# A graph, attention and expert layer on one core: opening with keys and values ahead of the edges, the shared expert's steps written out, last waits on SP

## The chip, the cores and the metric

The kernel runs on one core of one Trainium2 chip. The metric is the device time of one execution in microseconds (us). Engines: PE (TensorE, matrix products), DVE (VectorE), ACT (ScalarE), POOL (GpSimd), SP (SyncE, which here only issues transfers). Each runs its own list of instructions in order; they meet through semaphores.

## What is computed

```python
xn = layernorm(x)                                        # 1250 nodes x 512
x = x + gnn(xn, edges) + attention(xn)
x = x + moe(layernorm(x))
# gnn: (xn + sum over 21250 edges of xn[src] into dst) @ W1 -> relu -> @ W2
# attention, 8 heads: K = elu(k) + 1, Q = elu(q) + 1, KV = K^T v; out = Q KV / (Q . sum K)
# moe: shared expert swiglu(f @ sin) @ sout, a gate that picks a group and 2 of its 4 experts,
#      swiglu(f @ ein) @ expert_out[e] weighted by the gate
```

Products are of float16 pairs: each operand is split into a high and a low half, and three of the four half products are summed, so a 512-deep product of one tile is 12 matmuls.

## The kernel before

The 1250 nodes are ten tiles of 125 rows (T = 10, P = 125). All tiles of the work live in fixed places of SBUF; every wait is written by hand. Weights come as 31 units of 128x2048 float32 (1 MB) through two places of `stage`; for each, ACT writes the high half (`split_hi`, L466) and DVE the low half (`split_lo`, L780), and SP's loop (L325 to L329) loads unit u when unit u-2 is split (`w_lo`).

**Opening (to about 151 us).** Per tile t: DVE's `bn_stats` (L817) and `bn_aggr` give the variance, ACT the root (`roots`, L478), DVE a reciprocal and five small steps (`scales`, L832 to L837); ACT then normalises (`normal`: L486 and L489), DVE makes the low half (`low`, L907), PE turns the tile (`node_columns`, 8 transposes, L1355) and ACT copies it out (L494). PE multiplies it with WK (`keys`) and WV (`values`), 12 matmuls each (L1318); ACT evicts both, DVE finishes the keys (L912), and `state` (L1343) adds K^T v. `queries` (12 products of 12 matmuls, by feature block and column third) go with WQ. The 50 groups of 25 destination nodes make 25 pairs: for each pair DVE builds one-hot matrices from the edge lists (`edges`: L934 and eight times L939, ring of 3), PE multiplies them to a strip of the adjacency (`edges`, L1403) and ACT copies it out (`adjacency`, L533). `tables` (DVE, from two small PE products on the sorted destinations, L1329 and L1332) say which chunks of edges a pair needs; `edge_columns` (DVE) turn source and destination into keys.

PE's order in the opening is: node_columns(0), keys(0), node_columns(1), keys(1), edges(0), edges(1), values(0), and then per tile t from 1 to 9 node_columns(t+1), an edge pair, keys(t), a query product, a pair, values(t), a query product, a third pair for odd t, state(t-1). DVE's is: bounds of the chunks, bn_stats(0, 1), scales(0), low(0), edge_columns, tables, split_lo(WK), low(1), edges(0), bn_stats(2 to 5), edges(1), bn_stats(6 to 9), scales(1) for tiles 2 to 9, split_lo(WV), low(2), then the tiles. ACT's: root, normal(0), split_hi(WK), normal(1), node_columns(0, 1), root, normal(2), split_hi(WV), keys(0), adjacency(0), keys(1), adjacency(1), values(0), then the tiles.

After it PE runs the aggregation with the attention's products between (L1459, L1442), W1, W2, the second norm and the experts' first product (to 372 us).

**Shared expert (372 to 484 us).** 24 steps `sin(u, m2, c)` of 24 matmuls into a pair of the six banks. For each, ACT applies silu (L684), DVE multiplies the two halves into `h_s` (L1238), ACT writes the high half (L687) and POOL the low one (L402). PE's step n waits for DVE's product of step n-2 (counted from 1: `si_mul`). Between its products DVE also computes the gate's choice, ranks and slot tables (`choose_group` to `slot_tables`) and the low halves of seven expert units, mostly two at a time (`expert_units`).

**Routed experts (from 484 us).** The second shared product, then 27 slots of 128 rows: POOL gathers rows of `hid`, PE turns and multiplies them, ACT weights the result and POOL adds it to `out` with an indirect transfer (`put`, L433). POOL's list ends with waits for the last two such transfers; then all engines drain and meet at the block's end (L88).

## Time and profile before

| | |
|---|---|
| median of 3 runs | 727.27 us (724.92 to 731.13) |
| profiled execution | 728.44 us, span 726.7 us |
| PE busy | 678.9 us (93% of the span) |
| DVE, ACT, POOL busy | 309.6, 296.6, 181.5 us |
| PE's granted clock, mean | 0.986 of full speed |

The span is from the first to the last instruction on the core. PE is busy nearly throughout, so idle time of the others matters only where PE waits for it. Matmul times overlap in the lists: start-to-start distances, and the durations in the chain of waits, are what a matmul adds.

### The profile page before, as it was taken

How to read it: one execution, taken by the hardware profiler on the slowest of the kernel's cores; microseconds unless marked ns; L12 is line 12 of the kernel's file. 1: busy time of each engine (PE TensorE's matmuls, PEld its weight loads, DVE VectorE, ACT ScalarE, POOL GpSimd, SP SyncE). 2: the span in 40 equal slices, each digit the busy share in tenths (PEclk: the TensorE clock that was granted, in tenths of full speed). 3: DMA queues.
4: the chain of work that ended last, by engine and by line, in shares of the span. 5: the costliest groups of instructions: out<-in, count | busy, mean ns of one | idle time of the engine just before them, and what ended most of it. 6: DMA issues, size and time to landing. Idle time of an engine off the chain costs nothing.

```text
span 726.7 us, 12184 instructions
## 1 busy us (share of the span) xinstructions
PE 678.9 (93%) x3930; PEld 410.8 (57%) x3931; DVE 309.6 (43%) x695; ACT 296.6 (41%) x433; POOL 181.5 (25%) x206
## 2 busy tenths in 40 slices
PE   0599999999999999999999899999999899999993
PEld 0377667676555666666654445556555445555551
DVE  6798657547555553442306774212113432111110
ACT  4376655431366664544615423430005433222220
POOL 2010000027600111111221222232004656444441
PEclk9989999999999999999999999999999999999998
DMA  9211000002544123100110513105114987566653
GB/s 243 89 59 60 1 1 1 1 16 68 171 145 140 59 86 102 42 28 32 54 57 0 173 60 116 59 29 175 55 42 128 261 257 140 128 130 129 130 101 41
DMA packets 17742, 65.57 MB, mean 90 GB/s; under 512 B 2345, under 2 KB 2685, under 8 KB 13737
## 3 DMA queue, kind: packets, MB, share of 16 engines
q1 hardware_dynamic: 6911, 35.38, 14.8%
q0 software_dynamic: 7776, 21.24, 13.8%
q10 hardware_dynamic: 3018, 8.46, 3.6%
q8 instruction: 23, 0.38, 0.2%
q14 instruction: 14, 0.11, 0.1%
HBM read 49.79 MB, written 15.28 MB: 90 GB/s over the span
## 4 chain that ended last, share of the span: by engine, by line
PE 65%; issue 16%; DVE 7%; DMA 5%; POOL 3%; ACT 2%; DVEq 0%; SPq 0%; POOLq 0%; ACTq 0%
PE ps L1318 48%; PE ps L1459 6%; PE ps L1403 4%; PE ps L1603 3%; POOL he L388 2%; DMA got<-hid,gcur 2%; PE ps L1343 1%; DVE wslots L780 1%; DMA stage<-weights 1%; PE ps L1442 1%; ACT wslots L466 1%; DMA hid<-he 1%; PE ps L1619 1%; DVE st L817 1%; POOL out L433 1%
## 5 line engine op out<-in xcount | busy, mean ns | idle before, releaser
L1318 PE MATMUL ps<-wslots,heT 128*128 x648 | 145.5, 382 | 1.7 <-issue 1.1
L1318 PE MATMUL ps<-fT,wslots 128*128 128x417 f16 (+1 forms) x576 | 105.0, 343 | 5.5 <-DVE h_s L1238 5.5
L1318 PE MATMUL ps<-wslots,fT 128*125 128x512 f16 x480 | 107.1, 380 | 0.3
L1318 PEld LDWEIGHTS ps<-wslots,heT 128*128 128x128 f16 x648 | 63.3, 98 | 73.5 <-issue 4.7
L780 DVE SCALAR_TENSOR_TENSOR wslots<-stage,wslots 128x2048 f16<-128x2048 f32 (+1 forms) x31 | 72.0, 2334 | 54.4 <-ACT wslots L466 54.2
L1318 PEld LDWEIGHTS ps<-fT,wslots 128*128 128x128 f16 x576 | 56.0, 98 | 53.3 <-DVE h_s L1238 7.6
L1318 PEld LDWEIGHTS ps<-wslots,fT 128*125 128x125 f16 (+1 forms) x480 | 64.4, 136 | 35.6 <-DVE fT L1078 0.5
L1318 PE MATMUL ps<-wslots,xnT 128*125 128x512 f16 x240 | 59.6, 401 | 13.0 <-DVE wslots L780 11.9
L466 ACT ACTIVATE wslots<-stage 128x2048 f16<-128x2048 f32 (+1 forms) x31 | 58.6, 1904 | 21.2 <-DMA stage<-weights 18.7
L433 POOL DMA_INDIRECT out<-y,scur x27 | 47.4, 1756 | 61.5 <-ACT y L750 36.5
L388 POOL TENSOR_TENSOR he<-h,he 125x512 f16<-125x512 f32 x20 | 23.1, 1155 | 158.2 <-ACT he L644 158.2
L1288 DVE COPY heT<-ps 128x1024 f16<-128x1024 f16 x27 | 18.6, 689 | 96.3 <-PE ps L1603 96.3
L732 ACT ACTIVATE heT<-ps 128x1024 f16<-128x1024 f16 x27 | 27.6, 1022 | 64.6 <-PE ps L1603 49.9
L750 ACT ACTIVATE y<-ps,wsl 128x512 f32<-128x512 f32 x27 | 18.5, 685 | 83.7 <-PE ps L1318 83.7
L1318 PEld LDWEIGHTS ps<-wslots,xnT 128*125 128x125 f16 x240 | 32.9, 144 | 31.8 <-issue 9.2
L1318 PE MATMUL ps<-wslots,hsh 128*125 128x512 f16 x160 | 48.1, 382 | 0.0
L939 DVE TENSOR_SCALAR hot_key<-key_id,key 128x250 f16<-128x250 f16 (+1 forms) x200 | 45.2, 299 | 0.0
L402 POOL TENSOR_TENSOR hsl<-h_s,hsh 128x417 f32 (+1 forms) x24 | 22.6, 942 | 88.3 <-ACT hsh L687 88.3
L1459 PE MATMUL ps<-adjT,xn 125*128 125x417 f16 (+1 forms) x240 | 44.2, 340 | 0.0
L360 POOL TENSOR_TENSOR adjT<-adjT,ident 125x125 f16<-125x125 f16 x10 | 6.0, 604 | 136.8 <-ACT adjT L533 136.8
L419 POOL DMA_INDIRECT got<-hid,gcur x27 | 30.6, 1133 | 22.3 <-POOL gcur L416 22.3
L416 POOL COPY gcur<-gidx 128x1 uint32 (+1 forms) x27 | 22.3, 825 | 54.9 <-PE ps L1603 54.9
(235 smaller groups left out, 868.7 us busy)
## 6 DMA issues: line engine op xcount, KB each, us to landing
stage<-weights SPq DMA_DIRECT2D x31, 1024.0 KB, 5.0
hid<-he ACTq DMA_DIRECT2D x10, 500.0 KB
out<-acc ACTq DMA_DIRECT2D x10, 250.0 KB
x_sb<-x SPq DMA_DIRECT2D x2, 896.0 KB
out<-pad ACTq DMA_DIRECT2D x2, 256.0 KB, 2.2
x_sb<-x SPq DMA_DIRECT2D x1, 448.0 KB
got<-hid,gcur POOLq DMA_INDIRECT x27, 4.9
out<-y,scur POOLq DMA_INDIRECT x27, 4.9
```

Of the source, the lines that this page charges most:

```text
L388: pool.tensor_tensor(he[:, b, 1, j * 512:(j + 1) * 512], h32[:, j, :], he[:, b, 0, j * 512:(j + 1) * 512], ALU.subtract).then_inc(ei_lo, 1)
L402: pool.tensor_tensor(hsl[:, 2 * u + m2, at:at + w], h32_s[:, n % 2, 0:w], hsh[:, 2 * u + m2, at:at + w], ALU.subtract).then_inc(si_lo, 1)
L416: pool.tensor_copy(gcur[:, b:b + 1], gidx[:, bass.ds(j, 1)]).then_inc(idx_ok, 1)
L419: pool.indirect_dma_start(out=got[:, b, :], out_offset=None, in_=hid_dram[:, :], in_offset=bass.IndirectOffsetOnAxis(ap=gcur[:, b:b + 1], ...
L433: pool.indirect_dma_start(out=out[:, :], out_offset=bass.IndirectOffsetOnAxis(ap=scur[:, b:b + 1], axis=0), in_=y[:, b, :], in_offset=None ...
L466: act.activation(wslots[:, slot, 0, :], stage[:, half, :], ACT.Copy, scale=S_W).then_inc(w_hi, 1)
L732: act.activation(heT[b][:, 0, :, :], ps16[:, 4 + 2 * b, :].rearrange("p (h n) -> p h n", h=HB), ACT.Copy).then_inc(ht_hi, 1)
L780: dve.scalar_tensor_tensor(out=wslots[:, slot, 1, :], in0=stage[:, half, :], scalar=S_W, in1=wslots[:, slot, 0, :], op0=ALU.mult, op1=ALU. ...
L939: ins = dve.tensor_scalar(hot_key[:, place, at:at + w], key_id[:, lo:lo + w], float(p * 2 * KW), key[:, bass.ds(chunk + q, 1)], ALU.add, A ...
L1318: ins = pe.matmul(out_ap, left(lh, k), right(rh, k), start=start and k + lh + rh == 0, stop=stop and k == blocks - 1 and lh == 1)
L1403: ins = pe.matmul(ps[:, bank, lo:lo + w], hot_row[:, place, :, q], hot_key[:, place, at:at + w], start=False, stop=True, skip_group_check= ...
L1459: ins = pe.matmul(ps[:, banks[c], 0:w], xn[:, h, s, m * 128:(m + 1) * 128], adjT[:, s, at:at + w], start=s + h == 0, stop=s == T - 1 and h ...
```

## The change

Four things change, and nothing of what is computed:
- SP loads WK and WV right after x's first two tiles and dst_rows, each into its own place of `stage` and with its own semaphore, and the edge lists only after tiles 2 to 4 of x; the third unit waits for the low half of WK.
- The root is taken by POOL as var to the power -0.5, in three groups of tiles (0 to 1, 2 to 4, 5 to 9), so DVE's reciprocal falls away and ACT loads the table of Exp at once. DVE's `edge_columns` go to POOL as seven operations. WK is split in two halves, and keys(0) waits for the second in its middle.
- PE begins with 30 matmuls on constants (`warm`), does the keys and values of tiles 0 to 3 ahead of all pairs, in alternating banks, and the 25 pairs are spread 4, 4, 4, 4, 4, 5 over tiles 4 to 9.
- In the shared expert the steps are written out; blocks of DVE are cut smaller and the expert units are split one at a time. The last waits move from POOL to SP.

The new orders, as written:

```
PE:  warm(30) chunk_rows warm(2) node_columns(0) warm(5) keys(0) node_columns(1) warm(4) keys(1) values(0)
     values(1) tile_ranges node_columns(2) state(0) state(1) keys(2) node_columns(3) values(2) keys(3)
     node_columns(4) values(3) state(2); per t = 4..9: keys(t) edges node_columns(t+1) [query] edges values(t)
     [query] edges edges (edges) state(t-1)
ACT: Exp table, normal(0) first_hi node_columns(0) normal(1) split_hi(WV) node_columns(1) keys(0) keys(1)
     values(0) normal(2) values(1) node_columns(2) normal(3) edge_numbers keys(2) node_columns(3) normal(4)
     values(2) normal(5) keys(3) node_columns(4) values(3) split_hi(WQ); per t as PE, keys(t) first, normal(t+2)
DVE: bn_stats(0,1) scales(0) bounds low(0) first_lo(0) first_lo(1) low(1) ranges split_lo(WV) bn_stats(2..4)
     range_ends scales(1) keys(0) keys(1) low(2) tables low(3) bn_stats(5..9) keys(2) scales(2) low(4);
     per t = 4..9: edges low(t+1) keys(t-1) [t = 4: split_lo(WQ)] [queries] edges edges edges (edges)
DVE, shared expert, products 0..23 as numbers: 0 choose_group 1 2 choose_experts 3 choose_second 4 unit0 5
     count_choices 6 unit1 7 thresholds 8 place_choices 9 place_slots slot_rows 10 unit2 11 row_hots 12 unit3 13
     slot_columns 14 column_hots 15 unit4 16 17 slot_tables 18 unit5 19 20 unit6 21 22 23
```

The diff, cut to its core:

```diff
-        K_BANK = [2, 3] + [2] * (T - 2)
-        Q_MID = {4: 0, 5: 2, 6: 4, 7: 6, 9: 9}
-        Q_END = {4: 1, 5: 3, 6: 5, 7: 7, 8: 8, 9: 10}
+        EARLY = 4
+        K_BANK = [2, 3] * (EARLY // 2) + [2] * (T - EARLY)
+        V_BANK = [4, 1] * (EARLY // 2) + [4] * (T - EARLY)
+        Q_MID = {5: 1, 6: 3, 7: 5, 8: 7, 9: 9}
+        Q_END = {4: 0, 5: 2, 6: 4, 7: 6, 8: 8, 9: 10}
+        PAIRS_BY = [0, 0, 0, 0, 0, 4, 8, 12, 16, 20, PAIRS]
         def pairs_of(t):
-            return range(5 * t // 2, 5 * (t + 1) // 2)
+            return range(PAIRS_BY[t], PAIRS_BY[t + 1])
...
+            sp.dma_start(stage[:, 0, :], d["weights"][0]).then_inc(wk_in, 16)
+            sp.dma_start(stage[:, 1, :], d["weights"][1]).then_inc(wv_in, 16)
+            sp.dma_start(x_sb[0:112, 2:5, :], xv[0:112, 2:5]).then_inc(xa_in, 16)
+            sp.dma_start(x_sb[112:P, 2:5, :], xv[112:P, 2:5]).then_inc(xa_in, 16)
             sp.dma_start(dsti[:, :], d["dst_cols"]).then_inc(edge_in, 16)
             sp.dma_start(srci[:, :], d["src_cols"]).then_inc(edge_in, 16)
-            sp.dma_start(stage[:, 0, :], d["weights"][0]).then_inc(stage_in, 16)
-            sp.dma_start(x_sb[0:112, 2:6, :], xv[0:112, 2:6]).then_inc(xa_in, 16)
-            sp.dma_start(x_sb[112:P, 2:6, :], xv[112:P, 2:6]).then_inc(xa_in, 16)
-            sp.dma_start(x_sb[0:112, 6:T, :], xv[0:112, 6:T]).then_inc(xb_in, 16)
-            sp.dma_start(x_sb[112:P, 6:T, :], xv[112:P, 6:T]).then_inc(xb_in, 16)
-            sp.wait_ge(stage_in, 16)
-            sp.dma_start(stage[:, 1, :], d["weights"][1]).then_inc(stage_in, 16)
+            sp.dma_start(x_sb[0:112, 5:T, :], xv[0:112, 5:T]).then_inc(xb_in, 16)
+            sp.dma_start(x_sb[112:P, 5:T, :], xv[112:P, 5:T]).then_inc(xb_in, 16)
...
-            with sp.Fori(2, N_UNITS) as u:
-                sp.wait_ge(stage_in, 16 * u)
+            sp.wait_ge(w_lo, 1)
+            sp.dma_start(stage[:, 0, :], d["weights"][2]).then_inc(stage_in, 16)
+            with sp.Fori(3, N_UNITS) as u:
+                sp.wait_ge(stage_in, 16 * u - 32)
                 sp.sem_inc(passed, 1)
                 sp.wait_ge(w_lo, u - 1)
                 sp.sem_inc(passed, 1)
                 sp.dma_start(stage[:, u % 2, :], d["weights"][u]).then_inc(stage_in, 16)
+            sp.wait_ge(acc_out, 16 * T)
+            sp.wait_ge(pad_out, 32)
+            sp.wait_ge(added[0], 16 * (MAX_TILES // 2 + 1))
+            sp.wait_ge(added[1], 16 * (MAX_TILES // 2))
...
+            def roots(n, lo, hi):
+                pool.wait_ge(var_ok, n + 1)
+                pool.tensor_tensor(r1[:, 2, lo:hi], r1[:, 0, lo:hi], r1[:, 1, lo:hi], ALU.pow).then_inc(root_ok, 1)
+            pool.memset(r1[:, 1, :], -0.5).then_inc(part_ok, 1)
+            pool.wait_ge(part_ok, 1)
+            roots(0, 0, 2)
+            roots(1, 2, 5)
...
+            pool.wait_ge(edges_f, 2)
+            pool.tensor_scalar(whole[:, 0, :], srcf[:, :], 1.0 / P, 0.5 / P - 0.5, ALU.mult, ALU.add).then_inc(part_ok, 1)
+            pool.wait_ge(part_ok, 2)
...
+            pool.wait_ge(part_ok, 5)
+            pool.tensor_tensor(src_in[:, at], whole[:, 1, :], srcf[:, :], ALU.add).then_inc(cols_ok, 1)
+            pool.tensor_scalar(dstf[:, :], dstf[:, :], float(T), None, ALU.mult).then_inc(part_ok, 1)
+            pool.wait_ge(part_ok, 6)
+            pool.tensor_tensor(key[:, at], dstf[:, :], whole[:, 0, :], ALU.add).then_inc(cols_ok, 1)
+            roots(2, 5, T)
...
-            pool.wait_ge(added[0], 16 * (MAX_TILES // 2 + 1))
-            pool.wait_ge(added[1], 16 * (MAX_TILES // 2))
...
-            def roots(n, lo, hi):
-                act.wait_ge(var_ok, n + 1)
-                act.wait_ge(root_ok, n + 1)
-                act.activation(r1[:, 1, lo:hi], r1[:, 0, lo:hi], ACT.Sqrt).then_inc(root_ok, 1)
-                act.wait_ge(scale_ok, n + 1)
+            def first_hi():
+                act.wait_ge(wk_in, 16)
+                for n, done in enumerate((wk_hi, w_hi)):
+                    part = slice(n * UNIT // 2, (n + 1) * UNIT // 2)
+                    act.activation(wslots[:, SLOT_WK, 0, part], stage[:, 0, part], ACT.Copy, scale=S_W).then_inc(done, 1)
...
+                if t in (0, 2, 5):
+                    act.wait_ge(scale_ok, (0, 2, 5).index(t) + 1)
...
-                act.activation(cntT[0:EXPERTS, g * 8 * P:(g * 8 + n) * P].rearrange("p (t c) -> p t c", c=P),
-                               ps16[0:EXPERTS, 6 + g, 0:n * 128].rearrange("p (t c) -> p t c", c=128)[:, :, 0:P],
-                               ACT.Copy, scale=S_H).then_inc(cnt_ok, 1)
-            for n in range(1, 6):
-                sin(3, n // 3, n % 3)
+            HI_AFTER = {2: 0, 4: 1, 8: 2, 10: 3, 13: 4, 16: 5, 18: 6}
+            for n in range(24):
+                sin(n // 6, n % 6 // 3, n % 3)
...
-                var, root, inv1, tmp, fix, inv2, rs, shift = (r1[:, k, lo:hi] for k in range(8))
-                dve.wait_ge(root_ok, n + 2)
-                link(dve.reciprocal(inv1, root))
+                var, inv1, tmp, fix, inv2, rs, shift = (r1[:, k, lo:hi] for k in (0, 2, 3, 4, 5, 6, 7))
+                dve.wait_ge(root_ok, n + 1)
...
+                dve.wait_ge((wk_hi, w_hi)[n], 1)
+                part = slice(n * UNIT // 2, (n + 1) * UNIT // 2)
+                dve.scalar_tensor_tensor(out=wslots[:, SLOT_WK, 1, part], in0=stage[:, 0, part], scalar=S_W,
+                                         in1=wslots[:, SLOT_WK, 0, part], op0=ALU.mult, op1=ALU.subtract)\
+                   .then_inc((wk_lo, w_lo)[n], 1)
...
+            def warm(n):
+                pe.wait_ge(const_ok, 2)
+                rows = ones[:, :].rearrange("p (r c) -> p r c", r=1).broadcast_to((128, 4, 128))
+                for _ in range(n):
+                    pe.matmul(ps[:, 4, :], ones[:, :], rows, start=True, stop=True)
...
-                        lambda h, k: weight(SLOT_WK, h, k), KB).then_inc(k_ps, 1)
+                        lambda h, k: weight(SLOT_WK, h, k), KB,
+                        before_half=None if t else (w_lo, U_WK + 1)).then_inc(k_ps, 1)
...
+                    pe.wait_ge(k_act, EARLY)
...
+                elif p == 1:
+                    pe.wait_ge(v_done, EARLY)
...
+            for n in range(24):
+                sin(n // 6, n % 6 // 3, n % 3)
+                if n == 7:
+                    ranks()
+                if n == 16:
+                    slot_sums()
+                if n == 19:
+                    count_columns()
```

## Rows read from the trace of the kernel before

**Rows 1.** Page, first part: busy time, share of the span and instructions of each engine.

```profile
PE 678.9 (93%) x3930; PEld 410.8 (57%) x3931; DVE 309.6 (43%) x695; ACT 296.6 (41%) x433; POOL 181.5 (25%) x206
```

**Rows 2.** Windows of the opening: length, busy us per engine, PEclk, DMA share, GB/s.

```profile
30.00:40.00 10.00, 3.51 (x13) 1.98 (x12) 6.33 (x18) 8.66 (x13) 0.00 (x0) 0.68 0.17 46
40.00:50.00 10.00, 10.00 (x78) 7.81 (x77) 9.97 (x33) 6.30 (x10) 2.20 (x2) 0.98 0.15 61
```

**Rows 3.** PE's list in time: start us, us, instruction, idle before it.

```profile
18.94 4.98 PE L1318 MATMUL ps<-wslots,xnT 128*125 128x512 f16 x12 [5.39 <-DVE wslots L780]
```

**Rows 4.** Chain of waits, opening: start us, us, what.

```profile
37.07 4.47 PE ps L1318 x12
41.54 0.44 PE ps L1355 x8
...
43.16 1.15 PE ps L1403 x8
44.31 2.64 PE ps L1318 x12
...
48.10 1.00 PE ps L1343 x8
...
149.28 2.11 PE ps L1318 x12
```

**Rows 5.** Shared expert: PE's list, PE's waits (us, times, longest), ACT's list.

```profile
372.19 21.39 PE L1318 MATMUL ps<-fT,wslots 128*128 128x417 f16 x120
...
401.95 6.09 PE L1318 MATMUL ps<-fT,wslots 128*128 128x417 f16 x24 [3.02 <-DVE h_s L1238]
...
462.85 21.38 PE L1318 MATMUL ps<-fT,wslots 128*128 128x417 f16 x120
...
PE ps L1318 <- DVE h_s L1238: 5.5, 5, 3.0
...
394.51 0.55 ACT L687 ACTIVATE hsh<-h_s 128x416 f16<-128x416 f32 x1 [5.61 <-DVE h_s L1238]
```

**Rows 6.** The end: instructions of L88 (duration ns, start us) and POOL's last.

```profile
L88 POOLq DRAIN  x1: 4476/4476/4476, 722.0 to 722.0; - x1
...
717.08 1.57 POOL L433 DMA_INDIRECT out<-y,scur  x1 [3.32 <-DMA out<-y,scur]
```

**Rows 7.** Lists of DVE and ACT in the opening, columns as in rows 3.

```profile
5.20 0.42 DVE L843 TENSOR_REDUCE mnmx<-dst 84x2 f32<-84x256 int32 x1 [5.20 <-DMA dst<-dst_rows]
...
9.09 0.17 DVE L832 RECIPROCAL r<-r 125x2 f32<-125x2 f32 x1
...
16.50 2.29 DVE L780 SCALAR_TENSOR_TENSOR wslots<-stage,wslots 128x2048 f16<-128x2048 f32 x1
...
24.12 0.81 DVE L934 TENSOR_TENSOR hot_row<-row_id,src_in 128x1024 f16<-128x1024 f16 x1
...
26.53 2.46 DVE L817 BATCH_NORM_STATS2 st<-x_sb 125x6 f32<-125x512 f32 x4
...
10.27 0.81 ACT L486 ACTIVATE z<-x_sb,r 125x512 f32<-125x512 f32 x1 [1.69 <-DVE r L837]
11.12 0.63 ACT L489 ACTIVATE xn<-z 125x512 f16<-125x512 f32 x1
11.65 1.89 ACT L466 ACTIVATE wslots<-stage 128x2048 f16<-128x2048 f32 x1
...
14.82 0.99 ACT L494 ACTIVATE xnT<-ps 128x1000 f16<-128x1000 f16 x1
```

**Rows 8.** POOL's list: the addition of 125 columns beside DVE's edge work, and alone.

```profile
45.02 1.10 POOL L360 TENSOR_TENSOR adjT<-adjT,ident 125x125 f16<-125x125 f16 x1 [39.30 <-ACT adjT L533]
...
95.60 0.39 POOL L360 TENSOR_TENSOR adjT<-adjT,ident 125x125 f16<-125x125 f16 x1 [10.27 <-ACT adjT L533]
```

**Rows 9.** List of SP's issues in the opening: units 0 and 1 of the weights.

```profile
3.07 0.43 SPq L310 DMA_DIRECT2D stage<-weights  x1
...
11.00 0.37 SPq L316 DMA_DIRECT2D stage<-weights  x1
```

More of the change, by code:

```diff
@@ L535, in adjacency @@
                                ACT.Copy).then_inc(adj_out, 1)
-            roots(0, 0, 2)
+            act.wait_ge(const_ok, 2)
+            act.activation(sd[:, 0, :], ones[0:P, 0:1], ACT.Exp).then_inc(exp_ok, 1)
             normal(0)
-            split_hi(*first_units[0])
+            first_hi()
+            node_columns(0)
             normal(1)
-            node_columns(0)
+            split_hi(*first_units[1])
             node_columns(1)
-            roots(1, 2, T)
+            keys(0)
+            keys(1)
+            values(0)
             normal(2)
-            split_hi(*first_units[1])
-            keys(0)
-            adjacency(0)
-            keys(1)
-            adjacency(1)
-            values(0)
-            for t in range(1, T):
+            values(1)
+            node_columns(2)
+            normal(3)
+            edge_numbers()
+            keys(2)
+            node_columns(3)
+            normal(4)
+            values(2)
+            normal(5)
+            keys(3)
+            node_columns(4)
+            values(3)
+            split_hi(*first_units[2])
+            for t in range(EARLY, T):
                 pair = pairs_of(t)
+                keys(t)
+                adjacency(pair[0])
                 if t < T - 1:
@@ L556, in _ @@
                     normal(t + 2)
-                adjacency(pair[0])
-                if t >= 2:
-                    keys(t)
                 if t in Q_MID:
@@ L565, in _ @@
                     queries(Q_END[t])
-                if t % 2:
-                    adjacency(pair[2])
-                if t == 1:
-                    split_hi(*first_units[2])
-                if t == 2:
+                for p in pair[2:]:
+                    adjacency(p)
+                if t == EARLY:
                     act.wait_ge(small_in, n_small)
@@ L671, in _ @@
             act.wait_ge(hid_out, 16 * T)
-            def expert_units(u, n):
-                for q in range(n):
-                    split_hi(2 * u + (U_EXP + q), 2 * u + q, (U_EXP + q) % 2)
             def sin(u, m2, c):
@@ L1409, in _ @@
             pe.sem_inc(hot_used, RING)
+            warm(30)
+            pe.wait_ge(const_ok, 17)
+            chunk_rows()
+            warm(2)
             node_columns(0)
+            warm(5)
             keys(0)
             node_columns(1)
+            warm(4)
             keys(1)
+            values(0)
+            values(1)
+            tile_ranges()
+            node_columns(2)
+            state(0)
+            state(1)
+            keys(2)
+            node_columns(3)
+            values(2)
+            keys(3)
+            node_columns(4)
+            values(3)
+            state(2)
             pe.wait_ge(tab_ok, 1)
-            edges(0)
-            edges(1)
-            values(0)
-            for t in range(1, T):
+            for t in range(EARLY, T):
                 pair = pairs_of(t)
+                keys(t)
+                edges(pair[0])
                 if t < T - 1:
                     node_columns(t + 1)
-                edges(pair[0])
-                if t >= 2:
-                    keys(t)
                 if t in Q_MID:
@@ L1430, in _ @@
                     queries(Q_END[t])
-                if t % 2:
-                    edges(pair[2])
+                for p in pair[2:]:
+                    edges(p)
                 state(t - 1)
```

315 lines of the change are left out of this document (171 added, 144 removed).

## Prediction

> **What bounds the kernel now.** I read the page first: TensorE (PE) is busy 679 of 726.7 us [rows 1], so time can only come from PE's idle stretches, from PE running at its low clock, and from what follows its last matmul. The table by windows places the first: PE works 3.5 us of the fourth ten microseconds and from 40 us on it is full [rows 2]. PE's own list and the chain of waits say what ended each wait: keys(0) starts at 18.94, values(0) at 37.07, both after a weight split on DVE, and both run twelve 512-column matmuls in 4.5 to 5 us where the same product later takes 2.64 [rows 3, 4]. The window 30 to 40 shows the granted clock at 0.68 of full speed, that is partly at 1.2 of 2.4 GHz; for keys(0) the windows say 1.00, but 4.98 us for the twelve is the pace of 1.2 GHz. Two places remain: the shared expert, where PE waits 5.5 us in five waits for DVE's h_s [rows 5], and the end, where POOL drains for 4.5 us after the last scatter has landed [rows 6].
>
> **Opening, what before got done.** Full-clock prices [rows 4]: keys or values 2.64, node_columns 0.44, a pair of edges 1.15, a state step 1.00, a query product 2.11. At 41.54 PE has finished keys(0), keys(1), values(0), two node_columns and two pairs: 3 x 2.64 + 0.88 + 2.3 = 11.1 us of work. From there to 151.4 the chain of waits is PE alone. So the opening costs 41.5 - 11.1 = 30.4 us, and the question is how much work the new order has finished when it, too, never waits again.
>
> **Opening, the new chain.** Each time below is the end of a step, from durations in [rows 7].
> - DVE no longer begins with dst_rows but with x0, which is ahead of it in the queue; dst_rows was there at 5.20, so x0 is by 5.0. Two bn_stats (0.62 each), aggregates, one add: 6.7. POOL's pow over two columns is in no row; from below it is nothing, from above an addition of 125 columns beside DVE's edge work, 1.10 [rows 8]. I take 0.6, the middle, as two columns are few but a power is no addition: 7.3. Five of the six scale steps (9.09 on, 0.2 each): 8.4. bounds: 9.8.
> - ACT: normal(0) (0.81 + 0.63) 9.9. weights[0] was issued at 3.07 and landed at 11.0 [rows 9]; it is now issued 0.9 earlier with two edge lists less ahead, so about 9.5 to 10. Two halves (1.89 together): 11.9. The transposes wait only for low(0) at 10.6; node_columns(0) on ACT 12.9.
> - PE: warm(30) starts near 1.2. The low clock lasted 4.7 us of back-to-back matmuls at 18.94 and over 4 at 37.07; ten matmuls at 0.43 and twenty at 0.22 end at 9.9, when diag_ok arrives. keys(0) begins at 12.9 instead of 18.9, at full clock, second half after first_lo(1) at 13.2; ends 15.6.
> - ACT again: normal(1) 14.4, split_hi(WV) 16.3 (its megabyte follows the first by some 4 us, so 14), node_columns(1) 17.3. PE keys(1) 20.0, values(0) 22.6, values(1) 25.3 (split_lo(WV) 18.6).
> - DVE: split_lo(WV) 18.6, three bn_stats and aggregates 21.0, range_ends 22.6 with the second pow hidden under it, scales 23.7. ACT normal(2) 25.2, DVE low(2) 25.9: PE waits 0.5, then node_columns(2) 26.4, state(0) and state(1) 28.3, keys(2) 31.0 and so on without a wait: node_columns(3), values(2) 34.1, keys(3) 36.7, node_columns(4), values(3) 39.8, state(2) 40.8, keys(4) 43.4, edges(0) 44.5, node_columns(5) 45.0. The third pow and the edge columns (seven POOL operations on 168 columns, 0.5 each from the free 0.39 for 125) end near 34, under xb's bn_stats; edges(0) on DVE ends at 38.3.
> - One new wait: split_lo(WQ) stands before edges(1) on DVE and needs ACT's split_hi, which is behind values(3) (PE 39.8, ACT 40.4). hi 42.3, lo 44.6, edges(1) built 47.1 (2.42 for a pair). PE waits 45.0 to 47.1. Behind it on DVE are only edges(1) to (3).
> At 47.1 PE has done 5 keys, 4 values, 6 node_columns, 3 states, 1 pair: 13.2 + 10.6 + 2.6 + 3.0 + 1.2 = 30.6. The kernel before had 30.6 at 41.5 + (30.6 - 11.1) = 61.0. **Gain 13.9.** The same matmuls otherwise follow; the extra 41 warm matmuls lie in waits.
> After that each of tiles 5 to 8 has four pairs instead of 2.5: DVE 4 x 2.42 + low, keys, two queries = 12.3 us, PE 2 x 2.64 + 4 x 1.15 + 0.44 + 1.0 + 2 x 2.11 = 15.5. DVE still has 3 us to spare, so PE stays the bound. ACT's first Exp table load (1.28) moves from between keys to 0.8 us, worth nothing by itself as PE no longer waits there.
> Bounds: if the pow costs nothing, the gain is 0.6 more; if WK's transfer is 2 us late, or each pow 1.1 and POOL's edge columns 1.1 apiece beside DVE, the chain shifts by about 2 to 4. Range of the part 9 to 15.
>
> **Shared expert.** 24 steps at 21.38 / 5 = 4.26 [rows 5] and 1.9 for the three small products make 104.1; before took 484.15 - 372.19 = 112.0. The loss is 7.9: 5.5 waiting, the rest one step at the low clock (6.09 instead of 4.3). The cause is DVE holding a step's product behind all of choose_experts (ACT waited 5.61 for it) or behind two unit splits (4.5). In the new order no block between two products is over 3.3 us, and PE runs two steps ahead (it needs the product of step n-2). Walking it: products 0, 1, 2 at 382.9, 385.8, 390.3 are wanted for steps 3, 4, 5 at 385.0, 389.2, 393.5; product 4, behind choose_second at 397.8, wants step 7 at 402; unit 1's split (2.3) ends well before 410. Nothing is late. The first product still hangs on the store of the hidden tile at 381.8. I take 7.4 of the 7.9, between 5.5 and 7.9.
>
> **End.** The last scatter takes POOL from 717.08 to 718.65, then POOL waits for it to land, and the drain at the block's end begins at 722.0 and takes 4.48 [rows 6]. With the waits on SP, POOL goes to the drain after its issue at 718.7 while the scatter flies. If the drain has a fixed length it ends at 723.1, after the landing just before 722.0, and the end moves by 3.4; if it also needs the transfer, by nothing. No row splits the two; I take 3.4, as nothing was in flight when POOL drained for 4.48.
>
> **Sum.** 13.9 + 7.4 + 3.4 = 24.7. The profiled execution took 728.44, so 703.7; it stands 1.2 above the median 727.27, which gives 702.6. I name 703.5, one microsecond for a small new wait somewhere.
>
> **Where a page speaks against it.** POOL's additions took 0.39 to 1.10 [rows 8] and no row has a pow. The Trainium skill (GPSIMD Engine Reference, 2.1 Instruction dispatch) says that the first call of a freshly loaded GpSimd kernel also pays a code load of about 6 us that no instruction shows. No row here shows it; were it so for pow, scales(0) would be 5 us later, and by that page the sum would be some 20 instead of 24.7.
>
> **The rivals.**
> - The opening is paced by its latency chain more than I reckon: POOL's first pow or the megabyte of WK is 4 to 6 us late, ACT's first_hi stands behind normal(0), and everything up to edges(0) moves with it. For: both prices are missing in the trace, POOL stretched from 0.39 to 1.10 beside DVE. Against: ACT has to wait for WK until 9.5 anyway. Time 707 to 710. The page above gives this same case.
> - POOL's drain waits for its own transfer: the end gains nothing, 707.
> - DVE becomes the bound of tiles 4 to 9 (25 pairs in six tiles instead of ten): for, DVE is 10.0 us busy in the window 40 to 50 [rows 2]; against, 12.3 against 15.5 above. If a pair cost 3.4 instead of 2.42, each tile would lose 1 to 2 and the gain of the opening would fall by 5 to 8: 710 to 714.
> - Slower than before: pow on POOL. It stands in DVE's path before scales(0) and twice more with 1.5 and about 1 us of cover. The other gains are 11, the opening 14; a call would have to cost over 9 us each to eat all three. 728 at 9.5, 735 at 12. Against: the slowest POOL arithmetic of the opening is 1.10.
> - The change doesn't act: PE's low clock persists through keys(0) and keys(1) because the warm matmuls don't raise it. Then warm(30) itself runs to 14 us and delays the first columns by 3 to 4: 707 to 708.
>
> **Chances.** Forecast case (all three parts, 700 to 706) 0.52. Opening late or cold, or no gain at the end, or both (706 to 711) 0.32. DVE bound or several of these (711 to 720) 0.11. Within 1% of 727 0.03, slower 0.02. A measurement of this kernel tells about 1% from no change, so faster 0.95, same 0.03, slower 0.02. For 8 in 10 the range runs from 699 (pow at nothing, every wait gone, the last microsecond of the three parts) to 711.
>
> **What would show it.** keys(0) near 13 and twelve matmuls in 2.8; PE full from 26 on but for a wait of 2 us near 45 ended by DVE's hot_key; the adjacency product (L1459's group) beginning near 137.5 instead of 151.4; no wait on h_s and 104 us for the 24 steps; POOL's drain beginning right after its last scatter. Wrong if pow takes over 1.5 us, if WK lands after 11, if DVE's h_s or hot_key ends waits of PE in tiles 5 to 9, or if the drain still ends 4.5 us after the landing.

## The result, and the profile after

The changed kernel takes 707.14 us (median of 4 runs, 703.64 to 708.34) against 729.03 for the kernel before in the same comparison: a ratio of 0.970, 95% interval 0.964 to 0.976. Timed again in a later comparison it took 706.35 against 728.83: 0.970, interval 0.967 to 0.973. That is 22 us faster, inside the range of 699 to 711. The value 703.5 was 2.9 to 3.6 us too low.

The first part of the page, which answers to [rows 1], and PEclk in its second part:

```profile
span 705.8 us, 12231 instructions
PE 683.6 (97%) x3971; PEld 412.7 (58%) x3972; DVE 312.3 (44%) x695; ACT 295.3 (42%) x431; POOL 198.7 (28%) x217
...
PEclk9999999999999999999999999999999999999998
```

PE is busy 97% of a span that is 20.9 us shorter. Its busy time has risen by 4.7 us with no product added: the 41 warm matmuls count as work, and less of the rest runs at the low clock. TensorE's waits, grouped by what ended them (us in total, times, longest):

```profile
PE ps L1710 <- DMA got<-hid,gcur: 5.6, 4, 2.4
PE ps L1495 <- DVE hot_key L970: 2.1, 1, 2.1
PE ps L1407 <- POOL ones L346: 1.2, 1, 1.2
PE ps L1605 <- DVE z L841: 1.0, 1, 1.0
PE ps L1392 <- issue: 0.9, 4, 0.3
PE ps L1495 <- issue: 0.6, 1, 0.6
PE ps L1439 <- DVE xn L938: 0.5, 1, 0.5
```

No wait on a weight split or on h_s is left. One wait of the opening is new, the 2.1 us for hot_key. PE's list in time shows the opening, to be read against [rows 3, 4]:

```profile
12.84 2.80 PE L1392 MATMUL ps<-wslots,xnT 128*125 128x512 f16 x12 [0.17 <-ACT xnT L533]
...
17.18 7.98 PE L1392 MATMUL ps<-wslots,xnT 128*125 128x512 f16 x36 [0.23 <-ACT xnT L533]
25.09 0.18 PE L1418 MATMUL ps<-ident,rs 50*1 50x50 f16 x1
25.12 0.18 PE L1419 MATMUL ps<-ident,rs 50*1 50x50 f16 x1
25.38 0.61 PE L1439 MATMUL ps<-ident,xn 125*128 125x125 f16 x8
...
47.03 2.19 PE L1495 MATMUL ps<-hot_key,hot_row 128*128 128x250 f16 x8 [2.14 <-DVE hot_key L970]
...
49.09 3.55 PE L1392 MATMUL ps<-wslots,xnT 128*125 128x512 f16 x12
...
140.17 3.37 PE L1566 MATMUL ps<-adjT,xn 125*128 125x417 f16 x18
```

keys(0) starts at 12.84 and takes 2.80 us, the pace of the full clock, and from 25 to 44.9 us PE works without a gap above 0.6 us. Then it waits once, and what follows is slow: 2.19 us for a pair and 3.55 for twelve matmuls that take 2.8 elsewhere. The windows of the profile after give the granted clock there (length, busy us of each engine, PEclk, DMA share, GB/s):

```profile
30.00:40.00 10.00, 9.47 (x58) 6.19 (x57) 7.26 (x27) 8.32 (x14) 4.51 (x7) 1.00 0.09 39
...
47.00:48.00 1.00, 0.97 (x5) 0.67 (x6) 1.00 (x4) 0.63 (x1) 0.00 (x0) 0.63 1.01 426
48.00:49.00 1.00, 1.00 (x5) 0.63 (x4) 1.00 (x6) 0.00 (x0) 0.00 (x0) 0.50 0.95 401
49.00:50.00 1.00, 1.00 (x6) 0.59 (x4) 1.00 (x5) 0.60 (x1) 0.00 (x0) 0.50 0.04 16
50.00:51.00 1.00, 1.00 (x5) 0.61 (x4) 1.00 (x6) 0.00 (x0) 0.00 (x0) 0.67 0.03 8
```

The window 30 to 40, of which PE worked 3.5 us before [rows 2], is full. For most of the time from 47 to 51 the clock was at its lower level, 1.2 GHz (0.50; the windows at 0.63 and 0.67 are mixed). POOL's list gives the price that no row of before had, the power over two, three and five columns:

```profile
6.75 0.73 POOL L370 TENSOR_TENSOR r<-r 125x2 f32<-125x2 f32 x1 [0.95 <-DVE r L859]
20.75 1.06 POOL L370 TENSOR_TENSOR r<-r 125x3 f32<-125x3 f32 x1 [13.26 <-DVE r L859]
...
33.74 1.19 POOL L370 TENSOR_TENSOR r<-r 125x5 f32<-125x5 f32 x1
```

The shared expert in PE's list, where before had five waits for h_s [rows 5], and the end, where before drained for 4476 ns from 722.0 [rows 6]:

```profile
361.14 34.11 PE L1392 MATMUL ps<-fT,wslots 128*128 128x417 f16 x192
...
395.23 38.33 PE L1392 MATMUL ps<-fT,wslots 128*128 128x416 f16 x216
...
465.07 0.64 PE L1726 MATMUL ps<-bias,cntT 9*125 9x512 f16 x2
...
698.65 1.57 POOL L469 DMA_INDIRECT out<-y,scur  x1 [3.31 <-ACT y L784]
...
L88 POOLq DRAIN  x1: 7188/7188/7188, 698.4 to 698.4; - x1
L88 SPq COMPARE_BRANCH  x1: 38/38/38, 703.5 to 703.5; - x1
```

So five marks split the gain. The table gives their times in the two profiled executions, and the stage that each closes.

| mark | before | after | gain of the stage |
|---|---|---|---|
| adjacency product begins | 151.23 | 140.17 | 11.1 (opening; forecast 13.9) |
| shared expert begins | 372.19 | 361.14 | 0.0 |
| shared expert ends | 484.15 | 465.07 | 8.0 (forecast 7.4) |
| last y on ACT begins | 715.60 | 697.18 | -0.7 (routed experts) |
| span ends | 726.7 | 705.8 | 2.5 (end; forecast 3.4) |

The sum is 20.9 where 24.7 was forecast; the opening alone is 2.8 of the difference. The first row of the table carries chance on both sides. One of the runs below changes only the shared expert and leaves the opening of the kernel before as it was. The adjacency product, in the kernel before and in that run:

```profile
151.23 3.37 PE L1459 MATMUL ps<-adjT,xn 125*128 125x417 f16 x18
...
152.20 3.37 PE L1474 MATMUL ps<-adjT,xn 125*128 125x417 f16 x18
```

The same opening took 1.0 us longer. values(0) took 5.38 us there and 4.47 in [rows 4], with a granted clock of 0.50 and 0.88 in the window 40 to 42. Against that execution the opening's gain is 12.0 and not 11.1. The kernels with the new opening also start a little earlier or later: their first bn_stats begins between 4.61 and 5.07 us, as x arrives, and the rest moves with it. So a mark of the opening is good to some 0.2 us, and that of the kernel before to 1 us.

The routed experts' stage isn't touched by the change; before it took 231.5 us. In the thirteen other profiled executions it took 228.5 to 232.9 us, with PE's waits for gathered rows (got) at 2.4 in the shortest and 3.7 to 5.7 in the six longest. A difference of two medians of about 2 us can come from there, so the experiments are read by the marks first.

### The profile page after: what moved, and what is told of

Its sections match the earlier page's. It is cut to its first block, busy times and chain, and to the rows that moved or that the text cites. A ratio compares the mean times of both kernels' runs of the same rounds, so it can differ in the third digit from the quotient of the medians.

```text
span 705.8 us, 12231 instructions
## 1 busy us (share of the span) xinstructions
PE 683.6 (97%) x3971; PEld 412.7 (58%) x3972; DVE 312.3 (44%) x695; ACT 295.3 (42%) x431; POOL 198.7 (28%) x217
## 4 chain that ended last, share of the span: by engine, by line
PE 79%; DMA 8%; ACT 3%; DVE 3%; issue 3%; POOL 1%; POOLq 0%; ACTq 0%; DVEq 0%; SPq 0%
PE ps L1392 61%; PE ps L1566 6%; DMA stage<-weights 6%; PE ps L1495 4%; PE ps L1710 2%; PE ps L1549 1%; DMA out<-acc 1%; PE ps L1427 1%; PE ps L1614 1%; ACT wslots L503 1%; DMA got<-hid,gcur 1%; DVE wslots L814 1%; PE ps L1726 1%; PE ps L1605 1%; DMA x_sb<-x 0%
## 5 line engine op out<-in xcount | busy, mean ns | idle before, releaser
L1392 PE MATMUL ps<-fT,wslots 128*128 128x417 f16 (+1 forms) x576 | 102.4, 340 | 0.0
L814 DVE SCALAR_TENSOR_TENSOR wslots<-stage,wslots 128x2048 f16<-128x2048 f32 (+1 forms) x30 | 70.3, 2345 | 43.7 <-ACT wslots L503 43.7
L503 ACT ACTIVATE wslots<-stage 128x2048 f16<-128x2048 f32 (+1 forms) x30 | 57.0, 1905 | 22.9 <-DMA stage<-weights 20.4
L1392 PE MATMUL ps<-wslots,xnT 128*125 128x512 f16 x240 | 55.6, 384 | 0.4 <-ACT xnT L533 0.4
L438 POOL TENSOR_TENSOR hsl<-h_s,hsh 128x417 f32 (+1 forms) x24 | 34.1, 1421 | 68.7 <-ACT hsh L730 68.7
L452 POOL COPY gcur<-gidx 128x1 uint32 (+1 forms) x27 | 20.2, 748 | 55.0 <-PE ps L1710 55.0
L1495 PE MATMUL ps<-hot_key,hot_row 128*128 128x250 f16 (+1 forms) x200 | 32.3, 308 | 2.7 <-DVE hot_key L970 2.1
```

What stands on the lines that cost most here:

```text
L438: pool.tensor_tensor(hsl[:, 2 * u + m2, at:at + w], h32_s[:, n % 2, 0:w], hsh[:, 2 * u + m2, at:at + w], ALU.subtract).then_inc(si_lo, 1)
L452: pool.tensor_copy(gcur[:, b:b + 1], gidx[:, bass.ds(j, 1)]).then_inc(idx_ok, 1)
L503: act.activation(wslots[:, slot, 0, :], stage[:, half, :], ACT.Copy, scale=S_W).then_inc(w_hi, 1)
L814: dve.scalar_tensor_tensor(out=wslots[:, slot, 1, :], in0=stage[:, half, :], scalar=S_W, in1=wslots[:, slot, 0, :], op0=ALU.mult, op1=ALU. ...
L1392: ins = pe.matmul(out_ap, left(lh, k), right(rh, k), start=start and k + lh + rh == 0, stop=stop and k == blocks - 1 and lh == 1)
L1495: ins = pe.matmul(ps[:, bank, lo:lo + w], hot_row[:, place, :, q], hot_key[:, place, at:at + w], start=False, stop=True, skip_group_check= ...
```

## Experiments

The changed kernel ran again as a base for the others.

> The changed kernel as it is, beside the other three. If the profile's ledger is right, its median is 20 to 22 us below the kernel before and 2.5 to 4 us above the version that splits WQ's low part after the second product. It also tells whether the clock falls after the 2.1 us wait at the second pair in every execution: then its pair takes 2.19 and aggregation starts at 140.2; if the fall depends on chance, a second profile may show the pair at 1.3 and aggregation at about 138.4.

Measured: 706.35 us (704.03 to 708.67, 6 runs), ratio 0.970 as given above, 22.5 below the kernel before and 2.1 above the version without the wait (next below), where 2.5 to 4 was expected. PE's list and the windows of this execution, at the same wait:

```profile
46.92 1.30 PE L1495 MATMUL ps<-hot_key,hot_row 128*128 128x250 f16 x8 [2.14 <-DVE hot_key L970]
...
48.09 2.78 PE L1392 MATMUL ps<-wslots,xnT 128*125 128x512 f16 x12
...
48.00:49.00 1.00, 1.00 (x9) 0.67 (x7) 1.00 (x6) 0.60 (x1) 0.00 (x0) 1.00 0.86 360
...
138.40 3.37 PE L1566 MATMUL ps<-adjT,xn 125*128 125x417 f16 x18
```

The wait is the same 2.14 us, the clock stays at 2.4 GHz, the pair takes 1.30 instead of 2.19 and the next twelve 2.78 instead of 3.55, together 1.66 less. The adjacency product, and with it the aggregation, starts at 138.40, 1.8 us earlier. The opening's gain without the clock's fall is therefore 12.8 us against the profiled execution of the kernel before. The same kernel gives one or the other. Nine profiled executions of all these kernels have this wait; the clock fell behind it in three (140.17, 139.85 and 140.43 as start of aggregation) and not in six. From the end of the wait to the aggregation it takes 93.0 to 93.2 us in the three and 91.5 in each of the six, so the fall costs 1.5 to 1.7 us.

**WQ's low part behind the second pair** takes the wait itself away.

```diff
-                if t == EARLY:
-                    split_lo(*first_units[2])
                 ...
                 for p in pair[1:]:
                     edges(p)
+                    if p == 1:
+                        split_lo(*first_units[2])
```

> The changed kernel, with one step of DVE moved: the low half of WQ is made after edges(1) instead of before it, so edges(1) no longer stands behind ACT's high half. In the changed kernel TensorE waited 2.14 us for edges(1) at 44.9 (ended by DVE's hot_key), and its granted clock then was 0.50 to 0.67 from 47 to 51, where one pair took 2.19 instead of 1.14 and the next 24 matmuls 5.53 instead of 4.76. Theory: both losses come from this one position. The wait falls to under 0.3, the clock stays at 1.00, and the aggregation (the products of adjT with xn) starts at about 136.2 instead of 140.17 (2.14 + 1.05 + 0.77 = 4.0 earlier); whole kernel 3.5 to 4 us under the changed one, about 703. Rival: the wait only moves, to queries(0), which needs WQ's low half, or to edges(2) and edges(3), which are built 2.3 later: aggregation at 138 to 140. Second rival: DVE is too slow for four pairs in a row anyway, and edges(3) waits instead.

Measured: 704.28 us (704.07 to 705.53, 5 runs), ratio 0.966 (0.964 to 0.968). From PE's list:

```profile
44.92 1.27 PE L1495 MATMUL ps<-hot_key,hot_row 128*128 128x250 f16 x8
...
46.06 2.78 PE L1392 MATMUL ps<-wslots,xnT 128*125 128x512 f16 x12
```

The pair starts 2.0 us earlier than in the execution above, and aggregation at 136.35: 2.05 us before 138.40, 3.8 before 140.17. The wait cost its own length always and up to 1.7 us more when the clock fell, and nothing else hangs on it. queries(0) and (1), which need the split, weren't late. The time fell by 2.1 to 2.9 us where 3.5 to 4 was expected, and its interval still touches that of the changed kernel (0.967 to 0.973): the marks show this gain, the times alone hardly do.

**Matmuls in the wait.** `warm(9)` is put behind PE's wait for v_done ahead of the second pair.

> The changed kernel, with nine matmuls on constants put in front of edges(1) on TensorE (9 x 0.216 = 1.9 us, in the wait of 2.14). The wait for the data stays as long; only TensorE isn't idle in it. Theory: the 1.8 us lost after the wait (one pair 2.19 instead of 1.14, 24 matmuls 5.53 instead of 4.76) are the clock's alone and come back: aggregation at 138.3 instead of 140.17, edges(1) at 47.0 as before. Rival: the slowness from 47 to 51 has another cause (the transfer of the weights at 400 GB/s in the same microseconds, or DVE's ring): aggregation stays at 140.0 to 140.4 and the pair at 47 still takes 2.2.

Measured: 704.25 us (702.73 to 708.41, 4 runs), ratio 0.967 (0.964 to 0.971). The nine matmuls take 44.97 to 47.08, the pair starts at 47.29 at full clock, and aggregation at 138.75, 0.45 behind the 138.3 that was expected and 1.4 us better than 140.17. It is 0.35 behind the execution whose clock did not fall by itself, but keys(0) began 0.36 later here (13.08 and 12.72), so the filling itself cost nothing that can be seen. This is one execution, and six of nine kept the clock without any filling: that it prevents the fall is not shown. The time was lower than this can explain; in its profile the routed experts' stage was the shortest of all, 228.5 us. The version without the wait is the better remedy.

**No warm matmuls.** warm(30), warm(2), warm(5) and warm(4) are left out of PE's block (they compute nothing that is used).

> The changed kernel without its 41 matmuls on constants. Theory: keys(0) starts at 12.8 as before but runs at the low clock, its 12 matmuls in 4.6 to 5.0 instead of 2.64; node_columns(1), keys(1) and all behind them move by 2.1 to 2.4, since from keys(1) to node_columns(2) TensorE waited only 0.3 in all; aggregation at 142.3 to 142.6 instead of 140.17. Rival: the chain over DVE and ACT sets the opening and swallows it, as only values(1) has to end by 25.4: aggregation within 0.5 of 140.17. If both keys(0) and keys(1) run low, 144.5.

Measured: 708.71 us (706.62 to 709.38, 4 runs), ratio 0.971 (0.968 to 0.974). PE's list:

```profile
49.38 1.30 PE L1495 MATMUL ps<-hot_key,hot_row 128*128 128x250 f16 x8 [2.14 <-DVE hot_key L970]
...
50.55 2.78 PE L1392 MATMUL ps<-wslots,xnT 128*125 128x512 f16 x12
```

keys(0) starts at 12.97 and takes 5.04 us, 2.24 more than with them. Aggregation starts at 140.85, 2.45 behind 138.40, and 0.25 of that is the later start of keys(0). The expected 142.3 to 142.6 was reckoned from the execution whose clock fell; here it did not. The warm matmuls are worth 2.2 us of the 12.8.

**The power twice.** POOL takes each of the three roots a second time, ahead of DVE's release.

```diff
-                pool.tensor_tensor(r1[:, 2, lo:hi], ..., ALU.pow).then_inc(root_ok, 1)
+                pool.tensor_tensor(r1[:, 2, lo:hi], ..., ALU.pow).then_inc(part2_ok, 1)
+                pool.wait_ge(part2_ok, n + 1)
+                pool.tensor_tensor(r1[:, 2, lo:hi], ..., ALU.pow).then_inc(root_ok, 1)
```

> Each of POOL's three roots is taken twice (+0.73, +1.06 and +1.19 us on POOL). Theory: the first lies on the path, so keys(0) starts at 13.6 instead of 12.84; the second is hidden under range_ends; the third delays normal(5) and with it WQ's split and the second pair, whose wait grows by up to 1.2. Start of aggregation 141.0 to 142.1 instead of 140.17, time 0.8 to 2 us above the changed kernel. Rival: the WK transfer and its split, not the root, set keys(0) and the third root has slack: keys(0) at 12.84, no change within 0.3 us.

Measured: 708.26 us (707.18 to 710.14, 4 runs), ratio 0.972 (0.969 to 0.976). POOL's and PE's lists:

```profile
6.83 0.73 POOL L371 TENSOR_TENSOR r<-r 125x2 f32<-125x2 f32 x1 [1.02 <-DVE r L862]
7.64 0.70 POOL L373 TENSOR_TENSOR r<-r 125x2 f32<-125x2 f32 x1
...
13.69 2.80 PE L1395 MATMUL ps<-wslots,xnT 128*125 128x512 f16 x12 [0.37 <-ACT xnT L536]
...
26.86 0.61 PE L1442 MATMUL ps<-ident,xn 125*128 125x125 f16 x8 [0.71 <-DVE xn L941]
...
39.33 0.61 PE L1442 MATMUL ps<-ident,xn 125*128 125x125 f16 x8 [1.79 <-DVE xn L941]
```

Aggregation starts at 141.28, 2.9 us behind 138.40, more than expected; 0.2 of it is that x arrived later (4.89 and 4.70 us). The three repeats add 0.70, 0.85 and 1.18 on POOL, 2.7 in all. The first pushes keys(0) by 0.8; the second is not hidden under range_ends (DVE waits 0.54 for it, PE 0.71 for xn(2)); the third lengthens PE's wait for xn(4) from 0.53 to 1.79. So from x0 to the fifth tile the chain DVE, POOL, DVE, ACT is the bound, with PE's gaps at its joints, and every added root counts about in full. The root was cheap rather than hidden. The repeat, which can't be a first call, takes 0.70 against 0.73 for the first. The Trainium skill (GPSIMD Engine Reference, 2.1 Instruction dispatch) speaks of about 6 us of code load at the first call to a freshly loaded kernel of POOL; in the profile after, the first power started at 6.75, 0.2 us behind its input, and DVE went on at 7.52, so no such time shows.

**The shared expert alone.** The kernel before, with only the change's three lists of shared expert steps: ACT's, DVE's, and PE's, in which the three small products (ranks, slot sums, counts) stand one to four steps later than before.

> The kernel before, with the shared expert's new order alone (DVE's blocks cut smaller, units one at a time, ACT and TensorE to match); opening and end as before. Theory: the 24 steps and the three small products take 103.9 us instead of 112.0, no wait for h_s, and the whole kernel gets 8.0 us faster, 719 to 721 beside 727 to 729; the opening and the end do not depend on it. Rival: the gain in the stage is given back in the routed experts, where the weights' transfers then come later against the gathers: under 6 us in the whole kernel.

Measured: 722.13 us (721.18 to 724.58, 4 runs) against 729.61, ratio 0.991 (0.988 to 0.994). The stage runs from 373.16 to 477.09, 103.93 us, as in the changed kernel, with no wait for h_s. This part is worth 8.0 by the marks and 7.5 by the medians, whatever the opening does. The next four runs ask which of its edits does it. In three of them one edit is put back; PE's later places stay in all of them and no run takes them alone, but before PE had no wait at the small products.

**choose_second back behind choose_experts**, as one block ahead of product 3.

> The changed kernel with VectorE's choose_second moved back from behind gate product 3 of the shared expert to right behind choose_experts (one block, as before). Theory A, the order of VectorE's steps removed the waits: product 3 comes at about 386 instead of 381.75, step 5 wants it at 361.14 + 5 x 4.26 = 382.4, so TensorE waits 3.5 to 4 us there, with up to 2 us more if the clock falls behind it: shared expert 107.5 to 110 us instead of 103.9, time 3.5 to 6 us above the changed kernel. Theory B, the two weight units split in one go were the cause and this block had slack: stage within 1 us of 103.9, no wait above 1 us.

Measured: 706.38 us (705.14 to 706.67, 4 runs), ratio 0.969 (0.966 to 0.972); stage 103.93. From DVE's list:

```profile
383.18 0.59 DVE L1292 SCALAR_TENSOR_TENSOR h_s<-ps,sil_s 128x417 f32<-128x417 f32 x1
```

Theory A falls, and it had an error of one step: TensorE needs the product of step n-3 at step n as the products are counted here (from 0), so here product 3 is wanted at 359.46 + 6 x 4.26 = 385.0 and is done at 383.8. The split of this block has 1.2 us of slack; by itself it buys nothing.

**The choice of experts ahead of product 2**, where it stood before, with single weight units.

```diff
-                if n == 1:
+                if n == 0:
                     act.wait_ge(sel_ok, 1)
...
-            sin_steps(1, 3)
+            sin_steps(1, 2)
             choose_experts()
-            sin_steps(3, 4)
             choose_second()
-            sin_steps(4, 5)
+            sin_steps(2, 5)
```

> The changed kernel, with only the choice of experts put where it was before: exp right after the first product on ScalarE, choose_experts and choose_second both ahead of gate product 2 (counted from 0) on VectorE; weight units stay single. Chain theory (the 8 us was a sum of links, each edit took one): product 2 is done about 22.3 us behind the stage's start where TensorE wants it at 21.3, as in the kernel before (0.97 there), product 3 is then at 26 to 26.5 against 25.6 plus the wait: one wait of about 1 us, stage 104.5 to 106.5 instead of 103.9. Rival, the routing's place was the whole cause: waits of 4 us or more, stage above 109.

**Weight units in pairs**, with the routing steps where the change puts them.

```diff
-            HI_AFTER = {2: 0, 4: 1, 8: 2, 10: 3, 13: 4, 16: 5, 18: 6}
+            HI_AFTER = {2: (0, 1), 5: (2, 3), 11: (4, 5), 17: (6,)}
...
             choose_experts()
+            low_unit(0)
+            low_unit(1)
             sin_steps(3, 4)
             choose_second()
-            sin_steps(4, 5)
-            low_unit(0)
-            sin_steps(5, 6)
+            sin_steps(4, 6)
+            low_unit(2)
+            low_unit(3)
             count_choices()
...
```

> The changed kernel, with only the weight units split two at a time, at about the places of the kernel before (ScalarE after products 2, 5, 11, 17; VectorE 4.5 us in one go); routing steps stay where the change put them. Chain theory: product 3 comes at 25.6 us behind the stage's start just as TensorE wants it (25.6), product 4 at 30.3 against 29.9: waits under 1.5 us, stage 103.9 to 105.8. Rival, the pairs were the whole cause: waits of 4 us or more, stage above 109.

**Both orders together.**

> The two orders together in the changed kernel: choice of experts ahead of product 2 and units in pairs. Chain theory: product 3 comes at about 29.9 us behind the stage's start where TensorE wants it at 26.6 with the first wait: a wait of 3 us and the clock's fall behind it, stage 107.5 to 111, far more than the sum of the two alone. Rival, the two only add: the stage is longer by what the two runs above show together.

Measured, in this order: 707.71 us (ratio 0.971, 0.968 to 0.974), 715.38 (0.982, 0.978 to 0.986), 716.38 (0.983, 0.980 to 0.987). The stage takes 104.68, 113.04 and 113.20. PE's lists, first choice early, then pairs, then both:

```profile
382.77 12.90 PE L1391 MATMUL ps<-fT,wslots 128*128 128x416 f16 x72 [0.57 <-DVE h_s L1292]
```

```profile
361.39 34.45 PE L1386 MATMUL ps<-fT,wslots 128*128 128x417 f16 x192
402.00 0.33 PE L1667 MATMUL ps<-before,ones 125*125 125x80 f16 x1 [6.15 <-DVEq L1200]
...
402.34 40.58 PE L1386 MATMUL ps<-fT,wslots 128*128 128x416 f16 x216
```

```profile
381.61 4.39 PE L1386 MATMUL ps<-fT,wslots 128*128 128x416 f16 x24 [0.56 <-DVE h_s L1293]
389.02 11.60 PE L1386 MATMUL ps<-fT,wslots 128*128 128x417 f16 x48 [3.02 <-DVE h_s L1293]
402.83 0.25 PE L1667 MATMUL ps<-before,ones 125*125 125x80 f16 x1 [2.21 <-DVEq L1200]
```

The first stage is as expected (104.5 to 106.5). The other two are above their ranges (103.9 to 105.8 and 107.5 to 111), and the lengths alone would speak for the rivals: the pairs' stage is above 109, and the two runs' losses (0.75 and 9.1) nearly add up to the third's 9.3. The waits say otherwise. For those on h_s the chain theory holds: 0.57 us with the early choice alone, none with the pairs alone, 3.6 with both, and the wait of 3.02 is that of [rows 5]. Either edit takes it away. The three last and smallest waits of before (1.5 us together) come back in none of these runs, so what removed them is open. But my pairs run showed a third link that I had not reckoned: behind the second pair stands count_choices, and TensorE waits 6.15 us for its sums at the small products of the ranks, plus 2.25 for the low clock behind it (40.58 against 38.33). In the kernel before, the count stood ahead of the second pair, so this run isn't that kernel's order and doesn't say what pairs cost there. With both, the low clock costs another 3 us (48 matmuls in 11.60, where 72 take 12.90).

**Last waits back on POOL.** The four waits (acc_out, pad_out, added[0] and [1]) are taken from SP, and the last two stand on POOL as before.

> The changed kernel with the four last waits back on POOL in place of SP. By the marks, last y to end of span goes from 8.6 back to 11.1 to 11.3 us and the time rises by 2.5 us; POOL's DRAIN is 4476 ns and starts when the last scatter's increment has come. Rival: the drain waits for the scatter in any case, the end stays at 8.6 to 9 us and the time does not change.

Measured: 709.42 us (706.98 to 712.81, 4 runs), ratio 0.975 (0.971 to 0.979), 3.1 us above the changed kernel beside it; the two intervals overlap, and the marks decide.

```profile
695.98 1.57 POOL L465 DMA_INDIRECT out<-y,scur  x1 [3.31 <-DMA out<-y,scur]
...
L88 POOLq COMPARE_BRANCH  x1: 41/41/41, 700.9 to 700.9; - x1
...
L88 POOLq DRAIN  x1: 4474/4474/4474, 701.1 to 701.1; - x1
```

From the last scatter's start to the end of the span it takes 9.8 us, against 7.15 in the changed kernel: the edit is worth 2.7. The scatter is over on POOL at 697.55, POOL passes its waits at 700.9, 3.35 later, and drains for 4.47. In the changed kernel the drain isn't held by the waits, but it lasts 5.4 us from the end of the scatter (700.22 to the 705.6 where its 7188 ns end), and ends 2.1 us after SP has passed its own wait for the same scatter at 703.5. So it is neither of a fixed length nor held until the landing plus 4.5.

**The third root earlier.** WQ's low part behind the second pair, and POOL's third root ahead of the last operation that makes key (the multiplication stays ahead of it).

```diff
+            roots(2, 5, T)
             pool.wait_ge(part_ok, 6)
             pool.tensor_tensor(key[:, at], dstf[:, :], whole[:, 0, :], ALU.add).then_inc(cols_ok, 1)
-            roots(2, 5, T)
```

> The version with WQ's low part behind the second pair, and POOL's third root taken ahead of the multiplication and addition that make the edge keys. The third root starts at about 32.8 instead of 33.6, so DVE's wait for it shrinks from 1.6 to 0.8 and PE's wait of 0.53 for xn(4) goes: aggregation starts at 135.6 to 135.9 instead of 136.35, time 0 to 1 us below that version (703.5 to 704.5) and 2.5 to 3 us below the changed kernel. Rival: the edge keys, now 1.2 us later on POOL, hold the first pair, and the gain is below 0.2 us.

Measured: 704.18 us (702.33 to 704.74, 5 runs), ratio 0.965 (0.962 to 0.967). Aggregation starts at 136.01, above the expected 135.6 to 135.9 and 0.34 before the version without the move. keys(0) had begun 0.20 earlier (12.79 and 12.99), so the move itself is worth some 0.15. Reckoned from x's arrival the power started 0.8 us earlier, as expected, but it took longer:

```profile
32.90 1.48 POOL L370 TENSOR_TENSOR r<-r 125x5 f32<-125x5 f32 x1
```

PE's wait for xn(4) went from 0.53 to 0.37. The gain is below 0.2 us, as the rival had it, but not for its reason: PE has no wait at the first pair. The interval of the times ends where that of the changed kernel's second comparison (0.967 to 0.973) begins. Between the two versions without the wait (704.18 and 704.28) the times tell nothing.

## Why the prediction was right or wrong

- **Bound and places: right.** The three parts add up to 21.6 us by the marks (the routed stage took 0.7 back). The shared expert was shown by adding it to the kernel before and the end by taking it back. Of the opening, runs show the warm matmuls (2.2), the price of the roots and the new wait. No run takes out the early loads of WK and WV or PE's new order, which are left with most of the 11.1, and the two are not told apart; for them only the trace speaks, in which before's waits for the two splits (5.39 and 6.49) are gone.
- **The value** was 2.9 to 3.6 us too low. 707.14 lies in the band that the chances gave to a late or cold opening or to no gain at the end (706 to 711), though all three parts came, as the forecast case has it.
- **PE's steps of the opening up to 47 us: right within 0.9 us.** Forecast and found: keys(0) 12.9 and 12.84, end of values(1) 25.3 and 25.2, node_columns(2) ended 26.4 and 26.0, pair two 47.1 and 47.03. The power was put at 0.6 in the middle of 0 to 1.10 and took 0.73; its third call ended at 34.9 instead of near 34. edges(0) on DVE ended at 40.0 and not at 38.3, which cost nothing, as PE wanted it at 43.1. The wait of 0.5 forecast ahead of node_columns(2) did not come, one of 0.53 for xn(4) did.
- **"At 47.1 PE has done 30.6 ... gain 13.9": the step that failed.** The opening gained 11.1, inside the part's range of 9 to 15. The sum priced everything behind the warm matmuls at full clock, and so let a wait of 2 us end at full clock. In the profiled execution the clock fell to 1.2 GHz behind exactly that wait and cost 1.7 us; three of nine executions show it, so a single timing meets it by chance. Without it the gain is 12.8. Of the 1.1 that remain, 0.6 is a wait ended by "issue" at a later pair; 0.5 is not placed. The whole 1.1 is about what the opening of the kernel before differs by between its two executions (151.23 and 152.20), so only the fall of the clock is shown as a miss.
- **"The second pow hidden under it" (range_ends), "about 1 us of cover" for the third: wrong.** The repeat of the powers showed that all three lie on the path. It cost the forecast little, as their prices were small; what made the slower-than-before rival fall is the price, not the cover it was given.
- **Shared expert: mechanism right, size 0.6 low.** I took 7.4 of 7.9; the stage lost its 8.0 in full. "Behind all of choose_experts or behind two unit splits" named two links as causes, and the runs show that for h_s the two have to come together: the early choice alone costs 0.75 in the stage, and splitting choose_second off is worth nothing. "It needs the product of step n-2" was one step off: counted alike, step n needs product n-3, as the walk behind that sentence has it.
- **End: direction right, the term 3.4 was 2.5 to 2.7.** The step "if the drain has a fixed length" failed: the drain takes 4.48 when it begins after the landing, and 5.4 from the end of the scatter when it does not wait. The rival that it gains nothing fell with the run that put the waits back.
- **The other rivals.** DVE did not become the bound of tiles 4 to 9: one wait of 2.1 for hot_key at the first of them and none after. WK came in time, since keys(0) was at 12.84. The warm matmuls did raise the clock: keys(0) takes 2.80 with them and 5.04 without.
- **The microsecond for a small new wait** went in the right direction, but the sum needed 3.8: 2.8 in the opening, 0.9 at the end, 0.7 in the routed stage, less 0.6 in the shared expert.

## What to carry to other kernels

When a change fills an engine, ask of every wait that is left what TensorE's clock may do behind it: a wait of 2.1 us here costs 2.1 or 3.8 us, by chance, and moving one operation took it away whole, where filling it with matmuls on constants leaves its length. Cover has to be looked up for the engine that releases, not for the one that waits: the roots were covered by DVE's work at two places on paper, and each added root still moved the end of its chain. And where several long blocks delay one product, putting back one at a time shows little; the pair shows the wait, and a run that moves one block must keep the order of the others, or it measures a new link.

## What the runs showed of the hardware

- The same wait of TensorE, 2.14 us, which ended between 46.8 and 49.8 us of the span, after more than 15 us of nearly unbroken matmuls, was followed by the lower clock in three of nine executions and not in six. Where it fell, it did so at the wait or within 1.5 us of its end, and cost 1.5 to 1.7 us. Behind waits of 3.0 us (two executions) and 6.15 us (one) in the shared expert it fell each time; behind one of 2.2 us there it did not.
- A power of one tensor to another on POOL takes 0.73 us for 125 x 2, 1.06 for 125 x 3, 1.19 for 125 x 5, and between 0.70 and 1.18 at once again; another order beside DVE's work gave 1.48 for the same 125 x 5.
- POOL's drain at the block's end takes 4.47 to 4.48 us when its last scatter has landed (three executions). When POOL doesn't wait for it, the drain is recorded with 7.04 to 7.35 us (eleven executions) and ends 5.3 to 5.5 behind the scatter.
